# A routed feed-forward kernel: output products of split operands, key sums from ScalarE, normalisers 128 by 256

## The edit

- Output products of batches 0 to 6 become `three` of `mixed_hi`, `mixed_lo`, `qn_hi`, `qn_lo`. The high part of a normalised query chunk is made by VectorE for even chunks and by ScalarE for odd ones (`queries_hi`), the low part by GpSimd. The output of a chunk stands two chunks behind its key turn instead of one. Those of the last batch stay plain float32.
- The key sums are taken by the accumulating output of the ScalarE instruction that applies the activation to the keys; VectorE's reductions are gone.
- The normalisers are laid out as 128 partitions by 256 columns instead of 128 by 512, in twice as many matmuls of half the width; their addition, reciprocal and splits go over half the elements.
- Space is found by keeping the token columns `xT_raw` of three batches instead of all eight, and three slots of `qn` instead of four.
- GpSimd scatters all eight pieces of a batch behind the low parts, where it did four before the queries and four after.

The diff, cut to its core:

```diff
     col = np.arange(HD)[None, :]
-    put("spread", (p[:, None] % H == col // DH) & (p[:, None] // QUAD == col // P % (P // QUAD)))
+    put("spread", (p[:, None] % H == col // DH) & (p[:, None] // QUAD % 2 == col // P // (CH // 2)))
     low = p % QUAD >= H
     put("take", np.stack([np.where(low, -1, 1), low], 1))
...
         k_hi, k_lo = sb("k_hi", [P, TILES, HD], F32R), sb("k_lo", [P, TILES, HD], F32R)
         q_act = sb("q_act", [P, CH, S])
         gm = sb("gm", [P, HD])
-        mixed = sb("mixed", [P, CH, D])
+        mixed_hi, mixed_lo = sb("mixed_hi", [P, CH, D], F32R), sb("mixed_lo", [P, CH, D], F32R)
         kT = sb("kT", [P, KT_SLOTS, S])
         ksum = sb("ksum", [P, CH])
-        qn = sb("qn", [P, 4, S])
+        qn = sb("qn", [P, QN_SLOTS, S])
+        qn_hi, qn_lo = sb("qn_hi", [P, QN_SLOTS, S], F32R), sb("qn_lo", [P, QN_SLOTS, S], F32R)
         rows_2 = [sb(f"rows{i}", [P, TILES, TOPK, ROW]) for i in range(2)]
         zeros = sb("zeros", [P, BLK // P, ROW])
...
                     keep_split(ex)
+                if 1 <= b < B - 2:
+                    sp.wait_ge(zT_done, b)
+                    sp.dma_start(xT_slot(b + 2), xT[:, (b + 2) * S:(b + 3) * S]).then_inc(in_xT, 16)
                 if b < B - 1:
                     sp.wait_ge(n_step, N_STEPS * (b + 1))
-                    for i in range(2):
...
                     low(x_lo[:, :, :], x_raw[:, b * TILES:(b + 1) * TILES, :], x_hi[:, :, :]).then_inc(x_l, 1)
-                if b >= 2:
+                if 1 <= b < B:
+                    for c in range(CH):
+                        if c % 2:
+                            pool.wait_ge(qn_h_act, CH // 2 * (b - 1) + c // 2 + 1)
+                        else:
+                            pool.wait_ge(qn_h_dve, CH // 2 * (b - 1) + c // 2 + 1)
+                        at = c % QN_SLOTS
+                        low(qn_lo[:, at, :], qn[:, at, :], qn_hi[:, at, :]).then_inc(qn_l, 1)
+                if 2 <= b < B:
+                    scatter(b - 2, range(PIECES))
+                if b == B:
                     scatter(b - 2, range(TILES))
-                    if b < B:
-                        pool.wait_ge(q_pe, CH * b + 1)
-                    else:
-                        pool.wait_ge(o_pe, CH * (b - 1) + 4)
+                    pool.wait_ge(o_pe, CH * (b - 1) + 4)
                     scatter(b - 2, range(TILES, PIECES))
                 if b + 1 < B:
                     pool.wait_ge(xT_h, b + 2)
-                    low(xT_lo[:, :], xT_raw[:, (b + 1) * S:(b + 2) * S], xT_hi[:, :]).then_inc(xT_l, 1)
+                    low(xT_lo[:, :], xT_slot(b + 1), xT_hi[:, :]).then_inc(xT_l, 1)
             def store(n):
...
                 def output(c):
                     if c == 0:
-                        pe.wait_ge(m_first, b)
                         pe.wait_ge(x1_done, TILES * p)
+                        if cur:
+                            pe.wait_ge(m_first, b)
+                        else:
+                            pe.wait_ge(m_last, 1)
                     if c == CH // 2:
                         pe.wait_ge(m_second, b)
-                    pe.wait_ge(qn_done, CH * p + c + 1)
-                    mm(psO[:, :], mixed[:, c, :], qn[:, c % 4, :], start=c == 0, stop=c == CH - 1).then_inc(o_pe, 1)
+                    at = c % QN_SLOTS
+                    if cur:
+                        pe.wait_ge(qn_l, CH * p + c + 1)
+                        three(psO[:, :], mixed_hi[:, c, :], mixed_lo[:, c, :], qn_hi[:, at, :], qn_lo[:, at, :],
+                              start=c == 0, stop=c == CH - 1).then_inc(o_pe, 1)
+                    else:
+                        pe.wait_ge(qn_done, CH * p + c + 1)
+                        mm(psO[:, :], gm[:, c * D:(c + 1) * D], qn[:, at, :], start=c == 0, stop=c == CH - 1).then_inc(o_pe, 1)
                 def queries(c):
                     if c < 2:
                         pe.wait_ge(qn_done, CH * b)
                     else:
                         pe.wait_ge(fold_lo, 7)
-                    for c in range(CH):
-                        at = slice(c % 4 * QUAD, (c % 4 + 1) * QUAD)
-                        last = mm(psG[at, 1, :], ksd[:, c, :], q_act[:, c, :], start=c < 4, stop=c >= 4, tile_position=(0, c % 4 * QUAD))
+                    for i in range(CH // 2):
+                        for c in (i, i + CH // 2):
+                            for a in range(2):
+                                g = 2 * a + c // (CH // 2)
+                                last = mm(psG[g * QUAD:(g + 1) * QUAD, 1, 0:S // 2], ksd[:, c, :], q_act[:, c, a * S // 2:(a + 1) * S // 2],
+                                          start=i == 0, stop=i == CH // 2 - 1, tile_position=(0, g * QUAD))
                     last.then_inc(n_pe, 1)
                 def gram(h, tiles):
                                   vo[:, h * D:(h + 1) * D], start=True, stop=True, tile_position=(0, a * DH))
                     last.then_inc(m_pe, 1)
+                behind = 2 if cur else 1
                 if cur:
                     keys(0)
                     keys(1)
                         gate_mean()
                     if b == B and c == CH - 1:
                         turn_rows(0)
-                    if prev and c:
-                        output(c - 1)
+                    if prev and c >= behind:
+                        output(c - behind)
                 if prev:
-                    output(CH - 1)
+                    for c in range(CH - behind, CH):
+                        output(c)
                 if cur:
                     if b == 0:
...
                     n = CH * b + c
                     if n >= KT_SLOTS:
                         act.wait_ge(kr_pe, n - KT_SLOTS + 1)
-                        act.wait_ge(ksum_done, (n - KT_SLOTS) // 2 + 1)
-                    hi(kT[:, n % KT_SLOTS, :], bankA[c % 2], ACT.Relu, bias=bf_col[:, 0:1]).then_inc(kT_done, 1)
+                    if c == 0:
+                        act.wait_ge(ks_done, b)
+                    hi(kT[:, n % KT_SLOTS, :], bankA[c % 2], ACT.Relu, bias=bf_col[:, 0:1], accum_out=ksum[:, c:c + 1]).then_inc(kT_done, 1)
                 def key_hi(c):
                     act.wait_ge(kr_pe, CH * b + c + 1)
                         act.wait_ge(n_pe, b)
                         act.wait_ge(qn_done, CH * p + c + 1)
                     hi(q_act[:, c, :], bankA[c % 4], ACT.Relu, bias=bf_col[:, 0:1]).then_inc(q_done, 1)
+
+                def queries_hi(c):
+                    act.wait_ge(qn_done, CH * p + c + 1)
+                    act.wait_ge(o_pe, CH * p + max(c + 1 - QN_SLOTS, 0))
+                    at = c % QN_SLOTS
+                    hi(qn_hi[:, at, :], qn[:, at, :]).then_inc(qn_h_act, 1)
                 def tokens_hi():
                     if b == 0:
                         key(c + 1)
                     if cur:
                         key_hi(c)
+                    if cur and prev and c % 2:
+                        queries_hi(c)
                     for ex, at in SPLIT_AT.get(b, ()):
                         if c == at:
...
-                    def norm_half(h):
-                        half = slice(h * S // 2, (h + 1) * S // 2)
-                        act.wait_ge(n_step, N_STEPS * b + 2 + h)
-                        hi(r_hi[:, half], rn[:, 1, half]).then_inc(r_h, 1)
-                        hi(r_rest[:, half], rn[:, 1, half], scale=con("take")[:, 1:2]).then_inc(r_h, 1)
-
                     gram_copy(0)
                     if prev:
                         fill(p)
-                    act.wait_ge(r_l, b)
-                    norm_half(0)
-                    if b == B - 1:
-                        norm_half(1)
+                    act.wait_ge(r_l, 2 * b)
+                    act.wait_ge(n_step, N_STEPS * (b + 1))
+                    hi(r_hi[:, :], rn[:, 1, 0:S // 2]).then_inc(r_h, 1)
+                    hi(r_rest[:, :], rn[:, 1, 0:S // 2], scale=con("take")[:, 1:2]).then_inc(r_h, 1)
                     gram_copy(1)
-                    if b < B - 1:
-                        norm_half(1)
                     act.wait_ge(m_pe, 2 * b + 1)
                     act.wait_ge(o_pe, CH * b)
-                    hi(mixed[:, 0:CH // 2, :], bankA[2].rearrange("p (c d) -> p c d", d=D)).then_inc(m_first, 1)
+                    if b == B - 1:
+                        hi(gm[:, 0:HD // 2], bankA[2]).then_inc(m_last, 1)
+                    else:
+                        hi(mixed_hi[:, 0:CH // 2, :], bankA[2].rearrange("p (c d) -> p c d", d=D)).then_inc(m_hi, 1)
+                        act.wait_ge(m_pe, 2 * b + 2)
+                        hi(mixed_hi[:, CH // 2:, :], bankA[3].rearrange("p (c d) -> p c d", d=D)).then_inc(m_hi, 1)
             for b in range(B + 1):
...
                         dve.wait_ge(bc_pe, RELAYED * p + c + 1)
-                    if c >= 4:
-                        dve.wait_ge(o_pe, CH * p + c - 3)
```

(97 more changed lines are left out.)

7 lines of the change are left out of this document (4 added, 3 removed).

## The computation

```python
q, k, v = jnp.split(x @ W_qkv, 3, axis=-1)          # x (8, 512, 128)
q = relu(q @ W_f + b_f); k = relu(k @ W_f + b_f)    # per head
kv  = jnp.einsum('bhnd,bhne->bhde', k, v)
out = jnp.einsum('bhnd,bhde->bhne', q, kv)
normalizer = jnp.einsum('bhnd,bhd->bhn', q, k.sum(axis=2))
out = out / (normalizer[..., None] + 1e-06)
x = layernorm(x + out @ W_out + b_out)
# then: top 2 of 8 experts per token, gelu(x @ w1 + b1) @ w2 + b2, weighted, added, layernorm
```

## The kernel as it stood

| what | value |
|---|---|
| time, median of 3 runs | 445.35 us (444.73 to 445.49) |
| span of the profiled execution (its own time is not listed) | 443.0 us |
| busy PE, DVE, ACT, POOL | 416.4 (94%), 330.5 (75%), 275.3 (62%), 162.7 (37%) us |
| busy PE, 45 to 220 us | 175 of 175 us, granted clock 1.00 |
| busy PE, 220 to 255 us, 255 to 300 us | 34.54 of 35, 42.88 of 45 us, granted clock 1.00 |
| chain that ended last, PE's share | 85% |

### Profiler output for the unedited kernel

How to read it: one execution, slowest core, us unless ns; L and a number is a source line. 1 busy time by engine, 2 the same in 40 slices (tenths; PEclk the granted TensorE clock), 3 DMA queues, 4 the chain that set the end, 5 groups by cost and what they waited for, 6 DMA issues and landing times.

```text
span 443.0 us, 8811 instructions
## 1 busy us (share of the span) xinstructions
PE 416.4 (94%) x2724; PEld 332.3 (75%) x2724; DVE 330.5 (75%) x953; ACT 275.3 (62%) x554; POOL 162.7 (37%) x165
## 2 busy tenths in 40 slices
PE   7899999999999999999999989999999999999930
PEld 6777677677677677677677556599999999999920
DVE  3676988979978979979979997776674334477783
ACT  4855667667667667667667647278555655556555
POOL 3001002332332332331331320266777655555540
PEclk9999999999999999999999999999999999999985
DMA  8990520600600600500500470798998998498353
GB/s 219 323 220 18 168 72 12 190 26 14 191 24 13 191 26 13 191 24 14 169 24 14 121 249 14 225 352 276 246 283 272 322 302 241 154 382 288 122 159 104
DMA packets 44549, 69.42 MB, mean 157 GB/s; under 512 B 6791, under 2 KB 27788, under 8 KB 44376
## 3 DMA queue, kind: packets, MB, share of 16 engines
q1 hardware_dynamic: 35528, 58.26, 43.0%
q0 software_dynamic: 4544, 8.54, 5.6%
q10 hardware_dynamic: 4432, 2.07, 1.6%
HBM read 51.89 MB, written 18.40 MB: 159 GB/s over the span
## 4 chain that ended last, share of the span: by engine, by line
PE 85%; DVE 6%; issue 3%; DMA 2%; ACT 2%; POOL 1%; ACTq 0%; POOLq 0%; SPq 0%; DVEq 0%
PE psO L608 11%; PE psA L500 11%; PE psA L501 10%; PE psA L502 10%; PE psG L738 9%; PE psA L587 5%; PE psS L738 5%; PE psG L500 4%; PE psA L655 3%; PE psG L630 3%; PE psG L501 3%; PE psG L502 3%; PE psG L599 2%; PE psO L546 1%; PE psG L708 1%
## 5 line engine op out<-in xcount | busy, mean ns | idle before, releaser
L458 POOL DMA_INDIRECT expert_rows<-rows,pos x64 | 61.9, 968 | 95.0 <-PE psA L502 60.6
L483 POOL DMA_INDIRECT expert_results<-q_act,kT x56 | 55.5, 991 | 33.3 <-DVE q_act L1301 22.2
L763 ACT ACTIVATE kT<-psA,bf_col 128x512 f32<-128x512 f32 x64 | 44.0, 688 | 35.1 <-PE psA L502 34.7
L608 PE MATMUL psO<-qn,mixed 128*128 128x512 f32 x128 | 64.4, 594 | 0.0
L763 ACT ACTIVATE q_act<-psA,bf_col 128x512 f32<-128x512 f32 x64 | 44.1, 689 | 23.6 <-PE psA L502 23.1
L938 DVE TENSOR_TENSOR k_lo<-psA,k_hi 128x512 fp32r<-128x512 f32 x64 | 43.9, 687 | 16.3 <-ACT k_hi L763 15.7
L738 PE MATMUL psG<-x_raw,q_act 128*128 x384 | 46.9, 275 | 0.2
L738 PEld LDWEIGHTS psG<-x_raw,q_act 128*128 128x128 f32 x384 | 44.9, 192 | 0.6 <-issue 0.6
L587 PEld LDWEIGHTS psA<-cst,kT 128*128 128x128 f32 x256 | 31.2, 140 | 16.9 <-issue 5.6
L763 ACT ACTIVATE k_hi<-psA 128x512 fp32r<-128x512 f32 x64 | 38.1, 595 | 6.4 <-PE psA L587 6.1
L500 PE MATMUL psA<-xT_hi,wk_hi 128*128 128x512 f32 x64 | 41.2, 644 | 0.7 <-DVE wk_lo L938 0.7
(11 more groups left out here) (219 smaller groups left out, 1053.8 us busy)
## 6 DMA issues: line engine op xcount, KB each, us to landing
k_hi<-expert_weights SPq DMA_DIRECT2D x15, 578.0 KB, 5.4
k_lo<-expert_weights SPq DMA_DIRECT2D x15, 578.0 KB
w_more<-expert_weights SPq DMA_DIRECT2D x9, 578.0 KB, 6.1
expert_weights<-w_more SPq DMA_DIRECT2D x8, 512.0 KB, 2.9
kT<-expert_rows SPq DMA_DIRECT2D x28, 132.0 KB, 3.9
bc<-normalisers SPq DMA_DIRECT2D x14, 256.0 KB, 3.9
gm<-normalisers SPq DMA_DIRECT2D x14, 256.0 KB, 4.5
w_raw<-w SPq DMA_DIRECT2D x8, 256.0 KB, 3.4
```

Of the source, the lines that this page charges most:

```text
L458: pool.indirect_dma_start(xs, bass.IndirectOffsetOnAxis(ap=pos_2[o % 2][:, j, k:k + 1], axis=0), rows_2[o % 2][:, j, k, :], None).then_inc ...
L483: pool.indirect_dma_start(ys, bass.IndirectOffsetOnAxis(ap=xrow[r][:, c, D:D + 1].bitcast(I32), axis=0), yrow[u][:, c, :], None, bounds_ch ...
L608: mm(psO[:, :], mixed[:, c, :], qn[:, c % 4, :], start=c == 0, stop=c == CH - 1).then_inc(o_pe, 1)
L763: return act.activation(out_, in_, func, **kw)
```

## Expected

TensorE, busy nearly without a gap through the attention stage, was taken to bound the kernel. The terms -8.9 + 8.8 - 2 + 1 gave about -1 us, so 444.0 us was predicted, range 438.5 to 447.0.

## Timing with the edit

Slower: a run takes 4.9% more time than it did.

The changed kernel took 467.48 us (466.92 to 468.17, 4 runs) beside 445.42 us (444.73 to 445.72, 4 runs) of the kernel before. The ratio is 1.0491, 95% interval 1.0474 to 1.0509: 22 us slower, outside the range that was given.

A forecast was written before the change was run, and what follows sets the result against it.

The forecast's parts named there:

- The gain: Output products on TensorE: three split matmuls save 0.16 us on each of 56 products, 8.9 us in all.
- The wait at the end of the chunk loop: TensorE waits about 1.25 us for the last high and low query parts in each of seven batches, 8.8 us.
- VectorE off the path in the middle batches: VectorE swaps 1.2 us reductions for parts of 0.6 to 0.7 us; off the path there, so no term in the sum.
- Two microseconds back in batch 7: Last batch, where TensorE waited for VectorE's key parts: losing the reductions gives 2 us back.
- One microsecond for twice as many normaliser matmuls: Doubled number of normaliser matmuls on TensorE: an estimated 1 us lost over the eight batches.
- The strongest way to the other side: GpSimd's low parts also delay earlier chunks' outputs, about 0.5 us a batch, giving 447 us; slower had chance 0.30.

## Afterwards

### Why the prediction was wrong

The prediction was 444.0 us (its own sum, -1.1 us from 445.35 us, gives 444.3); 467.48 us were measured.

**The main cause.** The 56 subtractions of 128 by 512 that make the low query parts on GpSimd, 1.29 us each in the median, cost more than the split products gain. With subtractions of 64 columns, the third product taken with the high part instead and everything else kept, the kernel took 444.18 us in place of 467.48 us. They act in two ways. First, VectorE's conversions, scalar operations and two-input operations whose operands all lie in SBUF stand while a subtraction runs; with the normalisers read from PSUM and the conversions made by ScalarE (and TensorE doing 0.93 us more per batch) the kernel took 458.42 us. Second, output products wait for the low parts; with TensorE not waiting for them it took 458.38 us. With both taken away it took 449.63 us, those 0.93 us per batch still in it. In the chunk loop of a middle batch, 19.55 us in the change, the first step alone takes off 1.9 us (18.6 us with the 0.93 us in it), the second 1.7 us (17.85 us), and both 3.7 us (16.76 us with the 0.93 us in it), so they are of like size and add up.

**The gain, right.** It was said that a product of three split matmuls costs 0.16 us less than a plain one, 8.9 us over 56. An undisturbed chunk went from 2.00 to 1.84 us.

**The wait at the end of the chunk loop, right in kind and too small.** It was said that TensorE waits 1.25 us in a batch for the last high and low part, and no other wait of a middle batch was priced in the sum. In batch 6 the last two output products start 1.22 and 0.44 us later than the product before them would let them (two like products start 0.23 us apart). The chain was followed for the last chunk alone, but the two last low parts are made back to back, so the output before the last waits too. That holds without a late key turn: with the normalisers in PSUM and the conversions on ScalarE the same two starts were 0.90 and 0.44 us late. The timeline of PE in that kernel:

```profile
233.11 0.40 PE L508 MATMUL psO<-qn_hi,mixed_lo 128*128 128x512 f32 x1
234.24 0.50 PE L506 MATMUL psO<-qn_hi,mixed_hi 128*128 128x512 f32 x1 [0.73 <-POOL qn_lo L451]
...
234.81 0.40 PE L508 MATMUL psO<-qn_hi,mixed_lo 128*128 128x512 f32 x1
235.48 0.51 PE L506 MATMUL psO<-qn_hi,mixed_hi 128*128 128x512 f32 x1 [0.27 <-POOL qn_lo L451]
```

The term for all waits of a middle batch should have been 3.8 us: it was 33.30 us before, less eight times 0.16 gives 32.0 us, and about 35.8 us were measured.

**VectorE off the path in the middle batches: the step that failed.** It was argued that VectorE gives up reductions of 1.2 us each and takes on parts of 0.6 to 0.7 us, so that it has more room than before. By the durations without a subtraction beside them that holds (0.41 us for a conversion, 0.68 us for the others). But the conversion to the high part has a mean of 1.03 us, and normalisations that read the relayed normalisers from SBUF take up to 1.79 us, since they stand while GpSimd subtracts. The timelines of batch 6 show it: a normalisation of 1.78 us ends 0.54 us after a subtraction, the next low key part is late, and the key turn behind it starts 1.17 us late. In a kernel with plain outputs, subtractions on GpSimd that nobody reads raised the normalisation from 0.68 us to 0.93 and 1.28 us in the mean with the normalisers in its two SBUF tiles, and not at all with the normalisers in PSUM. The term that the sum put at nothing is the 1.9 us of a middle batch that went when VectorE was freed of those operands and of the conversions; together with the wait at the end that is the 3.8 us above but for about 0.2 us.

**Two microseconds back in batch 7, wrong in sign.** That batch's chunk loop went from 19.57 to 24.79 us. The reason for the gain was sound, though the row that it was read from lists only 1.3 us of waits: with the outputs left plain the loop fell to 17.06 us. But VectorE also makes the tables of blocks there and has little slack (busy 15.13 of those 17.06 us). With subtractions on GpSimd that nobody reads added to that kernel, the loop grew to 21.04 us, and the same 35 instructions of VectorE took 19.36 us.

**One microsecond for twice as many normaliser matmuls, not needed.** The group of them lists 1.93 us after and 1.92 us before.

**The strongest way to the other side named the right engine and half of the way.** GpSimd's low parts were to hold up the outputs of earlier chunks as well, by 0.5 us a batch. About that much came: in batch 6 the output of the last chunk but one waited too, and the two together were 1.66 us late in place of the 1.25 us of the sum; no output of chunks 0 to 5 waited for a low part. What it did not name is the other half, VectorE's late key parts. The net loss was 2.55 us in each middle batch and 5.2 us in the chunk loop of batch 7.

**It could have been read before.** The kernel before already has VectorE next to a GpSimd subtraction, in two places off the path. The timeline of DVE in the kernel before:

```profile
201.54 1.01 DVE L1112 CAST topf<-topi 128x8 f32<-128x8 uint32 x1
...
243.12 1.05 DVE L1038 TENSOR_SCALAR hist<-hist 1x8 f32<-1x8 f32 x1
```

The timeline of POOL in the kernel before, at the same times:

```profile
201.23 1.29 POOL L449 TENSOR_TENSOR xT_lo<-xT_raw,xT_hi 128x512 fp32r<-128x512 f32 x1 [4.37 <-ACT xT_hi L763]
...
242.85 1.29 POOL L449 TENSOR_TENSOR x_lo<-x_raw,x_hi 128x512 fp32r<-128x512 f32 x1 [7.03 <-ACT x_hi L763]
```

Instructions over eight elements of a partition took 1.0 us, and each ends 0.03 us after the subtraction beside it; the first of the two took 0.16 us in a batch in which it had no subtraction beside it (at 270.66 us). The Trainium skill, page "SBUF — State Buffer", section "SBUF: two separate sides", says that VectorE and GpSimd share a pair of SBUF ports as an exclusive lock, taken for the whole instruction, by VectorE's instructions in a two-port mode or with two SBUF inputs. This case's traces agree as far as they go, since they list operands and not modes: two-input normalisations from SBUF grew from 0.68 to as much as 1.79 us and conversions from SBUF to SBUF from 0.41 to as much as 1.50 us, and normalisations with an operand in PSUM stayed at 0.67 to 0.69 us.

**What stays open.** The 1.8 us lost before batch 1 are in the profiled run of the change, where PE waited 2.1 us for the transfer of the identity. Kernels with the same first instructions started batch 1 at 41.2 us (short subtractions) and at 43.3 us (operands in PSUM), beside 42.6 us of the change and 40.8 us of before, so the start varies by itself, and how much of it belongs to the change is not known. That the split outputs bring nothing even with short subtractions (444.18 beside 443.26 us with plain outputs) is traced to two waits in the middle batches, about 0.6 and 0.4 us; for the 2.2 us that they cost from batch 7 on, VectorE's four more conversions there are a likely cause that no run shows. Nor was it tried how the lag of two chunks and the three slots would do with another order of the parts.

### What to carry to other kernels

Before work goes to an idle GpSimd, look through VectorE's stream beside it: a conversion, scalar operation or two-input operation there that has all its operands in SBUF can stand until the GpSimd instruction ends, and on an engine in order all behind it stands too. Price the moved work by that, not by its own duration, and search the trace of before for tiny VectorE instructions that took as long as a GpSimd one. A gain of 0.16 us a product on the bounding engine is easily given back by a chain through three engines, 2.5 us long, at the end of every loop over the products.

### What the runs showed of the hardware that was not expected

- The hold-up does not depend on how much VectorE has to do: a `TENSOR_SCALAR` over 24 elements of one partition took 1.27 us beside a subtraction in the change and 0.17 us in the kernel before without. It also goes the other way: GpSimd's subtractions grew from 1.29 to 1.68 us when VectorE had just begun an instruction with two SBUF inputs.
- Not every instruction with all its operands in SBUF is held up. A reduction of 272 elements ran at its usual 0.42 us in the middle of a subtraction and ended 0.68 us before it. The timelines of DVE and POOL in the change:

```profile
277.98 0.42 DVE L1064 TENSOR_REDUCE tab<-past 1x17 f32<-1x272 f32 x1
...
277.68 1.40 POOL L461 TENSOR_TENSOR qn_lo<-qn,qn_hi 128x512 fp32r<-128x512 f32 x1 [0.36 <-DVE qn_hi L1243]
```

- A sum taken by the accumulating output of ScalarE adds an instruction of 0.19 us behind the activation of 0.69 us; it replaced half a reduction of 1.21 us on VectorE, and ScalarE had the room (busy 293.7 of the 464.2 us of the change).
